# Graph layer with routed feed-forward on one core: first steps and last steps of the feed-forward stage rearranged, with pair 14 finished by ScalarE and GpSimd

## The chip, the core and the metric

The kernel runs on one core of a Trainium2 chip. Its engines are PE (TensorE), DVE (VectorE), ACT (ScalarE), POOL (GpSimd) and SP (SyncE, which issues the DMAs here). The metric is the time of one execution on the device in microseconds (us). All computation is in 32-bit floats.

## What is computed

The input x holds 32 graphs of 256 nodes with 128 features. A graph layer is added to x, and to that a feed-forward layer in which every graph is sent to 2 of 8 experts. Each expert is 128 to 256 to 128 wide. Cut to what matters here:

```python
logits = jnp.mean(x, axis=1) @ Wr + br                 # one row per graph
routing_weights = jax.nn.softmax(logits, axis=-1)
expected_loads = routing_weights.sum(axis=0) * (N / B)
scale = jnp.where(expected_loads > capacity, capacity / expected_loads, 1.0)
routing_weights = jax.nn.softmax(routing_weights * scale, axis=-1)
top_w, top_i = jax.lax.top_k(rw_tok, K)                # K = 2
top_w = jax.nn.softmax(top_w, axis=-1)
h = gelu(x @ W1[e] + b1[e]); y = h @ W2[e] + b2[e]     # for the two chosen e
out = _layer_norm(w_dense * y summed over e, + x)      # with gamma and beta
x = x + out
```

## The kernel before

The graphs go in 16 pairs (n = 0 to 15); a pair has two graphs g, and a graph two tiles of 128 nodes by 128 features. The order on every engine is written out by hand, and semaphores join the engines. Three stages follow one another: the graph layer, the routing, and the feed-forward stage. x stays in SBUF as x_sb and takes the result in place; u is the normalized input of the feed-forward stage.

**Routing.** DVE runs a chain of small steps on `route` and `small` (32 rows, one per graph); routing_steps counts them, and names such as RT_OFFSETS are its values. ACT takes two exponentials (L630 and L636: of the logits, then of the scaled weights less their maximum), copies the turned u of the last three pairs out of PSUM (L634), loads the GELU table (L638), copies the chosen experts' first weights into w1_sel (choose_w1, L644, one call for each graph) and takes one tanh of half the difference of the two best weights (L654), which gives the second softmax. PE spreads values over partitions with small products and runs products whose results nobody reads (stay_warm).

**Feed-forward stage.** PE does hidden(n, g) (12 products by the high and low halves of w1 and u over both chosen experts) and output(n, g) (8 products by w2, which the trace shows as 16 instructions). ACT takes the GELU of each graph (L666), then chooses w1 for a later graph; once a pair it copies the high halves of u (split_u, L600). POOL makes their low halves (L427), the scale of the layer norm (L279 and L281, the power -1/2 of the variance), and adds b2 to u (L480) and beta to x (L483). DVE weighs the two experts' outputs (weigh, L1047, two steps a graph), takes statistics (L1059) and averages (L1065), centres the sum in PSUM and multiplies it by gamma (centre, L1071), and writes x_sb = sum * rstd + x_sb (scaled_tile, L1079). PSUM banks 4 to 7 hold the outputs of pairs n and n+1 in turn, so output(n) waits for the rows of pair n-2.

Between the hidden products of pair 0 and those of pair 1, PE runs mix_routes: it spreads the two weights, turns the dense weights, and makes the products for b2. RT_B2 marks that the b2 rows are there. For it wait SP (it stores b2 and reads it back, spread over all partitions), POOL (all its work of this stage) and PE ahead of pair 2.

**Tail.** For pairs 14 and 15 DVE works by graph: graph_sum (weighing, statistics, averages), graph_centre, graph_rows. POOL takes their scale by graph (graph_scale, L287 and L290). SP stores pairs 0 to 13 whole (L360) and the last four graphs singly (L364) and waits for all stores.

## Time and profile before

| | us |
|---|---|
| median of 3 runs | 262.47 |
| lowest and highest | 255.21, 263.85 |
| the profiled execution | 255.17 |
| its span, first to last instruction | 253.1 |
| PE busy | 236.5 (93%) |
| DVE busy | 198.3 (78%) |
| ACT busy | 188.4 (74%) |
| POOL busy | 149.3 (59%) |
| mean granted clock of TensorE | 0.991 |

All times of instructions come from the profiled execution and count from the start of its span. A row of the timeline merges instructions of one line and shape that follow one another, so its duration can cover several. "DVE x_sb L1079" behind an arrow names what ended an engine's idle time. PEld is PE's loading of weights. The ends of PE's products are modelled.

### The profile page before, as it was taken

What the parts mean: (1) busy time and instruction counts of PE and PEld (TensorE: products, weight loads), DVE (VectorE), ACT (ScalarE), POOL (GpSimd) and SP (SyncE); (2) the same over time, 40 slices, a digit from 0 to 9 for tenths busy, and PEclk for the clock granted to TensorE, in tenths of its full rate; (3) what the DMA queues carried; (4) which work ended last, traced back from release to release, by engine and by line L of the source; (5) the groups of instructions that cost most, each with busy time, mean ns of one, the idle gap of its engine ahead of it and who ended that gap; (6) DMA issues with size and microseconds to landing.
All of it is one profiled execution on the core that took longest, in us unless ns stands there. A gap on an engine that the chain in (4) does not pass through costs nothing.

```text
span 253.1 us, 6284 instructions
## 1 busy us (share of the span) xinstructions
PE 236.5 (93%) x1739; PEld 222.1 (88%) x1740; DVE 198.3 (78%) x756; ACT 188.4 (74%) x452; POOL 149.3 (59%) x250
## 2 busy tenths in 40 slices
PE   6889999999899999999898999999999999999940
PEld 5778888889899999999886899999999999999940
DVE  3999999998662899999805248788888888888885
ACT  4589999998174257766868998888888888887310
POOL 5556555555000388787970247777777777777622
PEclk9999999999999999999999999999999999999996
DMA  4996000000000000000000161111111111111111
GB/s 140 353 352 281 1 0 3 0 0 4 0 0 4 0 0 3 0 1 4 0 0 3 37 256 44 44 41 41 41 41 41 41 41 39 37 35 40 38 62 43
DMA packets 10339, 13.38 MB, mean 53 GB/s; under 512 B 936, under 2 KB 9808, under 8 KB 9936
## 3 DMA queue, kind: packets, MB, share of 16 engines
q1 hardware_dynamic: 10320, 13.15, 15.0%
q8 instruction: 9, 0.15, 0.2%
q14 instruction: 10, 0.08, 0.1%
HBM read 8.93 MB, written 4.21 MB: 52 GB/s over the span
## 4 chain that ended last, share of the span: by engine, by line
PE 80%; DVE 10%; POOL 4%; issue 2%; DMA 1%; ACT 1%; DVEq 0%; SPq 0%; POOLq 0%
PE psum L1168 78%; POOL rstd L281 2%; PE psum L1327 2%; DMA edges_col_i<-in_edges_col 1%; DVE stats L305 1%; DVE stats L1059 1%; DVE psum L1047 1%; DVE part_sum L1047 1%; DVE psum L1071 1%; DVE x_sb L1079 1%; POOL u L480 0%; POOL x_sb L483 0%; DVE mean_var L311 0%; DVE mean_var L1065 0%; DVE u L756 0%
## 5 line engine op out<-in xcount | busy, mean ns | idle before, releaser
L1168 PE MATMUL psum<-w_sb,hT 128*128 x512 | 62.3, 275 | 0.1
L666 ACT ACTIVATE hT<-psum,b_sel 128x256 f32<-128x256 f32 x128 | 50.1, 473 | 14.6 <-PE psum L1168 13.5
L1168 PEld LDWEIGHTS psum<-w_sb,hT 128*128 128x128 f32 x512 | 59.9, 192 | 0.2 <-issue 0.2
L1168 PE MATMUL psum<-z_hi,w_sel 128*128 128x256 f32 x256 | 53.2, 291 | 0.0
L281 POOL TENSOR_TENSOR rstd<-var_eps,minus_half 128x4 f32<-128x4 f32 x46 | 48.2, 1049 | 3.6
L1168 PEld LDWEIGHTS psum<-z_hi,w_sel 128*128 128x128 f32 x256 | 41.6, 189 | 0.4 <-issue 0.3
L644 ACT CAST w_sel<-w_parts 128x512 fp32r x64 | 36.7, 635 | 0.0
L1168 PE MATMUL psum<-z_lo,w_sel 128*128 128x256 f32 x128 | 36.0, 281 | 0.0
L296 POOL TENSOR_TENSOR minus_mean<-mean_var,minus_one 128x4 f32<-128x4 f32 x32 | 6.4, 201 | 49.9 <-DVE mean_var L311 49.1
L427 POOL TENSOR_TENSOR z_lo<-edge_sb,z_hi 128x512 fp32r<-128x512 f32 x16 | 20.6, 1285 | 18.8 <-ACT z_hi L600 18.8
L1168 PE MATMUL psum<-spread,b_bc 128*128 128x256 f32 x128 | 30.4, 380 | 0.2 <-issue 0.2
L305 DVE BATCH_NORM_STATS2 stats<-x_sb 128x6 f32<-128x128 f32 (+1 forms) x128 | 27.4, 275 | 0.1
L483 POOL TENSOR_TENSOR x_sb<-x_sb,beta_sb 128x512 f32 (+1 forms) x16 | 20.5, 1284 | 11.3 <-DVE b_rows L1033 11.3
L1168 PE MATMUL psum<-w_sel,z_hi 128*128 128x512 f32 x64 | 26.6, 415 | 0.6 <-DVE z_lo L709 0.6
L1168 PEld LDWEIGHTS psum<-spread,b_bc 128*128 128x128 f32 x128 | 23.1, 190 | 2.8 <-issue 0.3
L1168 PE MATMUL psum<-w_sel,z_lo 128*128 128x512 f32 x64 | 25.2, 393 | 0.0
L1047 DVE SCALAR_TENSOR_TENSOR part_sum<-psum,weight_bc,u 128x256 f32<-128x256 f32 x32 | 15.4, 481 | 11.6 <-PE psum L1168 11.4
L1168 PEld LDWEIGHTS psum<-z_lo,w_sel 128*128 128x128 f32 x128 | 24.3, 190 | 0.0
L501 ACT ACTIVATE b_bc<-x_sb,shift,rstd 128x128 f32 (+1 forms) x48 | 20.3, 492 | 4.9 <-POOL shift L299 4.9
L1079 DVE SCALAR_TENSOR_TENSOR x_sb<-psum,rstd,x_sb 128x128 f32 (+1 forms) x64 | 18.2, 344 | 6.6 <-POOL rstd L281 5.0
L578 ACT COPY b_bc<-psum 128x512 f32<-128x512 f32 x16 | 9.4, 588 | 18.1 <-PE psum L1168 18.1
L1071 DVE SCALAR_TENSOR_TENSOR psum<-psum,mean_var,gamma_sb 128x128 f32<-128x128 f32 x64 | 19.7, 354 | 1.2
(170 smaller groups left out, 474.7 us busy)
## 6 DMA issues: line engine op xcount, KB each, us to landing
x_sb<-in_x SPq DMA_DIRECT2D x7, 512.0 KB, 8.7
out_y<-x_sb SPq DMA_DIRECT2D x14, 256.0 KB, 2.1
b_bc<-b_hbm SPq DMA_DIRECT2D x1, 1792.0 KB, 6.6
hT<-in_w SPq DMA_DIRECT2D x1, 1024.0 KB, 7.3
w_sb<-in_w SPq DMA_DIRECT2D x1, 1024.0 KB, 9.8
x_sb<-in_x SPq DMA_DIRECT2D x2, 256.0 KB, 3.8
out_y<-x_sb SPq DMA_DIRECT2D x4, 128.0 KB, 1.7
adj_sb<-in_adj SPq DMA_DIRECT2D x1, 256.0 KB, 4.8
```

The costliest lines, as they stand in the source:

```text
L281: nc.gpsimd.tensor_tensor(cut(rstd, s, T), cut(var_eps, s, T), minus_half[:, :], ALU.pow).then_inc(scale_ready, 1)
L305: last = nc.vector.bn_stats(cut(stats, s, T * 6, t * 6, 6), src[:, t * D:(t + 1) * D])
L427: nc.gpsimd.tensor_tensor(cut(uT_lo, s, G * N), cut(uT_sb, n, G * N), cut(uT_hi, s, G * N).bitcast(f32), ALU.subtract).then_inc(uT_lo_read ...
L483: nc.gpsimd.tensor_tensor(pair, pair, beta_sb[:].unsqueeze(1).to_broadcast([P, T, D]), ALU.add).then_inc(x_beta_ready, 1)
L501: last = nc.scalar.activation(cut(z, s * T + t, D), cut(x_sb, n, T * D, t * D, D), ACT.Identity, bias=cut(shift, s, T, t, 1), scale=cut(rs ...
L578: nc.scalar.copy(cut(yT, s, G * N), banks[s]).then_inc(y_copied, 1)
L644: last = nc.scalar.copy(cut(w1_sel, (s * G + g) * TOP + k, 2 * EW) .rearrange("p (h e) -> p h e", h=2), chosen)
L666: last = nc.scalar.activation(cut(hT, ((s * G + g) * TOP + k) * FC + c, N), banks[2 * g + k][:, c * N:(c + 1) * N], ACT.Gelu, bias=b1_sel[ ...
L1047: nc.vector.scalar_tensor_tensor(out=part if k == 0 else src, in0=src, scalar=cut(weight_bc, n, G * TOP, g * TOP + k, 1), in1=cut(u, n, T ...
L1071: last = nc.vector.scalar_tensor_tensor(out=summed(s, t), in0=summed(s, t), scalar=cut(mean_var, s, 2 * T, 2 * t, 1), in1=gamma_sb[:], op0 ...
L1079: return nc.vector.scalar_tensor_tensor(out=tile, in0=summed(s, t), scalar=cut(rstd, s, T, t, 1), in1=tile, op0=ALU.mult, op1=ALU.add)
L1168: return nc.tensor.matmul(out_, lhsT, rhs, start=start, stop=stop)
```

## The change

- ACT: the table load stands directly behind the first exponential, ahead of the three copies. The second exponential becomes tanh(v/2), and DVE makes exp(v) = (1 + tanh) / (1 - tanh) from it with three steps and sums with a fourth. The tanh of the difference and the third choice of w1 move behind the GELU of graph (0, 0); the fourth choice stands behind the GELU of graph (0, 1).
- PE: output(0, 0) comes directly behind the hidden products of pair 0, then the first two steps of mix_routes (spread_routes), hidden(1, 0), the rest of mix_routes, output(0, 1), hidden(1, 1).
- POOL: the additions of b2 and beta for pair 15 come before the scale of pair 13. It makes the shift (-mean * rstd) for the graphs of pair 14, multiplies the first of them by gamma and adds it to x_sb.
- ACT, behind its last GELU, writes sum * rstd + shift for the four tiles of pair 14 from PSUM to u.
- DVE centres pair 14 no more and writes none of its rows. It does the multiplication by gamma and the addition for the second graph of pair 14 (128x256 each). The rows of pair 13 stand behind both weighings of graph (14, 0), and not between them.
- SP stores the first graph of pair 14 when POOL is done, then the first graph of pair 15, the second of pair 14 and the second of pair 15.

The diff, without the new semaphores' declaration:

```diff
@@ -359,10 +361,18 @@
                              cut(x_sb, n, T * D).rearrange("p (b k) -> p b k", b=G)).then_inc(result_stored, 16)
-            for b in range(B - 2 * G, B):
-                sp.wait_ge(result_ready, NP - 2 + b - (B - 2 * G) + 1)
+            def store_graph(b):
                 sp.dma_start(out[b].rearrange("(p c) d -> p (c d)", p=P),
                              cut(x_sb, b, C * D)).then_inc(result_stored, 16)
+            sp.wait_ge(pool_result_ready, 1)
+            store_graph(B - 2 * G)
+            sp.wait_ge(result_ready, NP - 2 + 1)
+            store_graph(B - 2)
+            sp.wait_ge(result_ready, NP - 2 + 2)
+            store_graph(B - 2 * G + 1)
+            sp.wait_ge(result_ready, NP - 2 + 3)
+            store_graph(B - 1)
             sp.wait_ge(result_stored, 16 * (NP - 2 + 2 * G))
...
@@ -458,31 +468,66 @@
+            def add_b2(n):
+                if isinstance(n, int) and n == FIRST:
+                    pool.wait_ge(b2_in, 16)
+                if not isinstance(n, int) or n >= FIRST:
+                    b2_pair = cut(b2_bc, n, G * D).rearrange("p (g d) -> p g d", g=G)
+                    u_pair = cut(u, n, T * D).rearrange("p (g c d) -> p g c d", g=G, c=C)
+                    nc.gpsimd.tensor_tensor(u_pair, u_pair, b2_pair.unsqueeze(2).to_broadcast([P, G, C, D]),
+                                            ALU.add).then_inc(u_b2_ready, 1)
+            def add_beta(n):
+                pair = cut(x_sb, n, T * D).rearrange("p (t d) -> p t d", t=T)
+                nc.gpsimd.tensor_tensor(pair, pair, beta_sb[:].unsqueeze(1).to_broadcast([P, T, D]),
+                                        ALU.add).then_inc(x_beta_ready, 1)
             def turn(i, r):
...
                 if live(i - 3):
-                    n, s = i - 3, (r + 1) % 2
-                    if isinstance(n, int) and n >= NP - 2:
-                        for g in range(G):
-                            pool.wait_ge(means_ready, 2 * NP + G * n + g + 1)
-                            graph_scale(pool, n, s, g, 2 * NP + NP - 2 + G * (n - (NP - 2)) + g)
-                    else:
-                        pool.wait_ge(means_ready, 2 * NP + G * n + G)
-                        layer_norm_scale(pool, n, s, 2 * NP)
+                    pool.wait_ge(means_ready, 2 * NP + G * (i - 3) + G)
+                    layer_norm_scale(pool, i - 3, (r + 1) % 2, 2 * NP)
                 if live(i - 1):
-                    n = i - 1
-                    if isinstance(n, int) and n == FIRST:
-                        pool.wait_ge(b2_in, 16)
-                    if not isinstance(n, int) or n >= FIRST:
-                        b2_pair = cut(b2_bc, n, G * D).rearrange("p (g d) -> p g d", g=G)
-                        u_pair = cut(u, n, T * D).rearrange("p (g c d) -> p g c d", g=G, c=C)
-                        nc.gpsimd.tensor_tensor(u_pair, u_pair, b2_pair.unsqueeze(2).to_broadcast([P, G, C, D]),
-                                                ALU.add).then_inc(u_b2_ready, 1)
-                    pair = cut(x_sb, n, T * D).rearrange("p (t d) -> p t d", t=T)
-                    nc.gpsimd.tensor_tensor(pair, pair, beta_sb[:].unsqueeze(1).to_broadcast([P, T, D]),
-                                            ALU.add).then_inc(x_beta_ready, 1)
-            turns(pool, 3, turn)
+                    add_b2(i - 1)
+                    add_beta(i - 1)
+            for i in range(4):
+                turn(i, i % 2)
+            with pool.Fori(2, NP // 2) as j:
+                turn(2 * j, 0)
+                turn(2 * j + 1, 1)
+            add_b2(NP - 1)
+            add_beta(NP - 1)
+            pool.wait_ge(means_ready, 2 * NP + G * (NP - 3) + G)
+            layer_norm_scale(pool, NP - 3, 1, 2 * NP)
+            def graph_shift(g):
+                mean = cut(mean_var, 0, 2 * T).rearrange("p (t k) -> p t k", k=2)[:, g * C:(g + 1) * C, 0]
+                nc.gpsimd.tensor_tensor(cut(minus_mean, 0, T, g * C, C), mean, minus_one[:, 0:C],
+                                        ALU.mult).then_inc(last_shift_steps, 1)
+                pool.wait_ge(last_shift_steps, 2 * g + 1)
+                pool.wait_ge(scale_ready, 2 * NP + NP - 2 + g + 1)
+                nc.gpsimd.tensor_tensor(cut(shift, 0, T, g * C, C), cut(minus_mean, 0, T, g * C, C),
+                                        cut(rstd, 0, T, g * C, C), ALU.mult).then_inc(last_shift_steps, 1)
+            for g in range(G):
+                pool.wait_ge(means_ready, 2 * NP + G * (NP - 2) + g + 1)
+                graph_scale(pool, NP - 2, 0, g, 2 * NP + NP - 2 + g)
+                graph_shift(g)
+            rows = cut(u, NP - 2, T * D, 0, C * D).rearrange("p (c d) -> p c d", c=C)
+            pool.wait_ge(u_normed, 1)
+            nc.gpsimd.tensor_tensor(rows, rows, gamma_sb[:].unsqueeze(1).to_broadcast([P, C, D]),
+                                    ALU.mult).then_inc(u_gamma_ready, 1)
+            pool.wait_ge(u_gamma_ready, 1)
+            graph = cut(x_sb, NP - 2, T * D, 0, C * D)
+            nc.gpsimd.tensor_tensor(graph, graph, cut(u, NP - 2, T * D, 0, C * D),
+                                    ALU.add).then_inc(pool_result_ready, 1)
+            for g in range(G):
+                pool.wait_ge(means_ready, 2 * NP + G * (NP - 1) + g + 1)
+                graph_scale(pool, NP - 1, 1, g, 2 * NP + NP - 2 + G + g)
...
@@ -629,13 +674,13 @@
                                  accum_out=small[:, 1:2]).then_inc(routing_exps, 1)
+            nc.scalar.preload_act_table(ACT.Gelu)
             for n in range(NP - LAST, NP):
...
             act.wait_ge(routing_steps, RT_BELOW)
-            nc.scalar.activation(route[:, 9 * X:10 * X], route[:, 8 * X:9 * X], ACT.Exp,
-                                 accum_out=small[:, 4:5]).then_inc(routing_exps, 1)
-            nc.scalar.preload_act_table(ACT.Gelu)
+            nc.scalar.activation(route[:, 9 * X:10 * X], route[:, 8 * X:9 * X], ACT.Tanh,
+                                 scale=0.5).then_inc(routing_exps, 1)
...
@@ -647,15 +692,14 @@
             act.wait_ge(routing_steps, RT_OFFSETS)
-            for m in range(G + 1):
-                choose_w1(m // G, m % G, load_offsets(ACTIVATION, m, 1))
-                if m == 0:
-                    act.wait_ge(routing_steps, RT_DIFF)
-                    nc.scalar.activation(small[:, 9:10], small[:, 8:9], ACT.Tanh).then_inc(routing_exps, 1)
+            for g in range(G):
+                choose_w1(0, g, load_offsets(ACTIVATION, g, 1))
             act.wait_ge(routing_steps, RT_B1)
...
                 more = 2 if not isinstance(n, int) else min(NP - 1 - n, 2)
+                if isinstance(n, int) and n == 0:
+                    first = load_offsets(ACTIVATION, G, 1)
                 if more:
...
@@ -668,8 +712,14 @@
                     last.then_inc(gelu_ready, 1)
-                    if g == 0 and more:
+                    if g == 0 and isinstance(n, int) and n == 0:
+                        act.wait_ge(routing_steps, RT_DIFF)
+                        nc.scalar.activation(small[:, 9:10], small[:, 8:9], ACT.Tanh).then_inc(routing_exps, 1)
+                        choose_w1(1, 0, first)
+                    elif g == 0 and more:
                         choose_w1((s + 1) % 2, 1, offsets[0:TOP])
+                    if g == 1 and isinstance(n, int) and n == 0:
+                        choose_w1(1, 1, offsets[0:TOP])
                 if more == 2:
...
@@ -680,6 +730,14 @@
                 turn(n, n % 2)
+            for g in range(G):
+                act.wait_ge(last_shift_steps, 2 * g + 2)
+                for c in range(C):
+                    t = g * C + c
+                    last = nc.scalar.activation(cut(u, NP - 2, T * D, t * D, D),
+                                                banks[4 + g][:, (C + c) * D:(C + c + 1) * D], ACT.Identity,
+                                                bias=cut(shift, 0, T, t, 1), scale=cut(rstd, 0, T, t, 1))
+                last.then_inc(u_normed, 1)
...
@@ -1003,6 +1061,11 @@
             dve.wait_ge(routing_exps, 2)
+            chain(nc.vector.tensor_scalar(col(10), col(9), -1.0, 1.0, ALU.mult, ALU.add), routing_steps, rt)
+            chain(nc.vector.reciprocal(col(10), col(10)), routing_steps, rt)
+            chain(nc.vector.scalar_tensor_tensor(out=col(9), in0=col(9), scalar=1.0, in1=col(10), op0=ALU.add,
+                                                 op1=ALU.mult), routing_steps, rt)
+            chain(nc.vector.tensor_reduce(small[:, 4:5], col(9), AX.X, ALU.add), routing_steps, rt)
             chain(nc.vector.reciprocal(small[:, 5:6], small[:, 4:5]), routing_steps, rt, False)
...
@@ -1122,15 +1185,15 @@
-            def graph_sum(n, g, between=None):
+            def graph_sum(n, g, after=None):
...
                 weigh(n, g, n % 2, 0)
-                if between is not None:
-                    between()
                 dve.wait_ge(part_ready, G * n + g + 1)
                 weigh(n, g, n % 2, 1)
+                if after is not None:
+                    after()
                 dve.wait_ge(sum_ready, G * n + g + 1)
...
@@ -1143,7 +1206,7 @@
-                dve.wait_ge(centred_ready, G * n + g + 1)
+                dve.wait_ge(centred_ready, G * (n - 1) + g + 1)
                 dve.wait_ge(scale_ready, 2 * NP + NP - 2 + G * (n - (NP - 2)) + g + 1)
...
@@ -1151,14 +1214,19 @@
             graph_sum(NP - 2, 0, lambda: scaled_rows(NP - 3, 1))
-            graph_centre(NP - 2, 0)
-            graph_sum(NP - 2, 1, lambda: graph_rows(NP - 2, 0))
-            graph_centre(NP - 2, 1)
-            graph_rows(NP - 2, 1)
+            graph_sum(NP - 2, 1)
             graph_sum(NP - 1, 0)
...
             graph_sum(NP - 1, 1)
+            dve.wait_ge(u_normed, G)
+            rows = cut(u, NP - 2, T * D, C * D, C * D)
+            nc.vector.tensor_tensor(rows.rearrange("p (c d) -> p c d", c=C), rows.rearrange("p (c d) -> p c d", c=C),
+                                    gamma_sb[:].unsqueeze(1).to_broadcast([P, C, D]),
+                                    ALU.mult).then_inc(u_gamma_last, 1)
             graph_rows(NP - 1, 0)
+            dve.wait_ge(u_gamma_last, 1)
+            graph = cut(x_sb, NP - 2, T * D, C * D, C * D)
+            nc.vector.tensor_tensor(graph, graph, rows, ALU.add).then_inc(result_ready, 1)
             graph_centre(NP - 1, 1)
...
@@ -1415,13 +1483,16 @@
-            def mix_routes():
+            def spread_routes():
...
                                     ident[0:B, 0:B]).then_inc(routing_products, 1)
+            def mix_routes():
                 pe.wait_ge(routing_steps, RT_MIXED)
...
@@ -1471,9 +1542,15 @@
             pe.wait_ge(w2_in, 16)
-            turn(0, 0)
+            offsets = load_offsets(TENSOR, 0)
+            for g in range(G):
+                hidden(0, 0, g)
+            output(0, 0, 0, offsets)
+            spread_routes()
+            hidden(1, 1, 0)
             mix_routes()
-            turn(1, 1)
+            output(0, 0, 1, offsets)
+            hidden(1, 1, 1)
             pe.wait_ge(routing_steps, RT_B2)
...
@@ -1505,12 +1582,12 @@
 RT_TURNED = 16
-RT_DIFF = 19
-RT_B1 = 20
-RT_WEIGHTS = 23
-RT_DENSE = 25
-RT_MIXED = 27
-RT_B2 = 28
+RT_DIFF = 23
+RT_B1 = 24
+RT_WEIGHTS = 27
+RT_DENSE = 29
+RT_MIXED = 31
+RT_B2 = 32
...
```

## Rows read from the trace of the kernel before

**Rows 1.** The page's chain that ended last, share of the span by engine.

```profile
PE 80%; DVE 10%; POOL 4%; issue 2%; DMA 1%; ACT 1%; DVEq 0%; SPq 0%; POOLq 0%
```

**Rows 2.** Busy time by stretch: PE, PEld, DVE, ACT, POOL, granted clock, DMA, GB/s.

```profile
131.00:132.00 1.00, 0.65 (x8) 0.58 (x8) 0.26 (x2) 0.55 (x2) 0.24 (x1) 1.00 0.00 0
...
150.00:200.00 50.00, 50.00 (x438) 50.00 (x437) 40.88 (x158) 44.21 (x102) 38.17 (x39) 1.00 0.11 37
...
244.00:253.00 9.00, 0.00 (x0) 0.00 (x0) 6.10 (x22) 0.00 (x0) 2.00 (x5) 0.75 0.13 45
```

**Rows 3.** Timeline of ACT, 129 to 140 us: start, duration, operation, count, idle before.

```profile
129.91 1.64 ACT L593 ACTIVATE u<-x_sb,shift,rstd 128x128 f32<-128x128 f32 x4
...
134.00 1.07 ACT L634 COPY edge_sb<-psum 128x512 f32<-128x512 f32 x2 [0.87 <-PE psum L1327]
...
135.27 1.28 ACT L638 ACT_TABLE_LOAD   x1
136.57 1.14 ACT L644 CAST w_sel<-w_parts 128x512 fp32r x2
137.61 0.20 ACT L654 ACTIVATE small<-small 32x1 f32<-32x1 f32 x1
...
139.79 1.53 ACT L666 ACTIVATE hT<-psum,b_sel 128x256 f32<-128x256 f32 x4
```

**Rows 4.** Timeline of PE, 136 to 150 us.

```profile
136.78 1.13 PE L1168 MATMUL psum<-count_row,ones 128*128 128x256 f32 x4
137.81 0.36 PE L1168 MATMUL psum<-z_hi,w_sel 128*128 128x256 f32 x1
...
140.84 0.43 PE L1168 MATMUL psum<-spread_w,ones 32*128 32x64 f32 x2
...
141.67 1.48 PE L1168 MATMUL psum<-biases_sb,expertT 8*32 8x128 f32 x10 [0.37 <-DVE expertT L1029]
...
149.54 0.36 PE L1168 MATMUL psum<-z_hi,w_sel 128*128 128x256 f32 x1
```

**Rows 5.** Timeline, 10 to 16 us: two products of whole tiles on DVE.

```profile
11.47 0.69 DVE L709 TENSOR_TENSOR z_lo<-b_bc,z_hi 128x512 fp32r<-128x512 f32 x1
...
12.71 0.28 DVE L784 TENSOR_TENSOR u<-nets_sb,a_sb 128x128 f32<-128x128 f32 x1
```

**Rows 6.** Timelines of ACT and of PE's weight loads, 239 to 243 us.

```profile
239.79 1.57 ACT L666 ACTIVATE hT<-psum,b_sel 128x256 f32<-128x256 f32 x4 [1.65 <-PE psum L1168]
...
241.59 1.86 PEld L1168 LDWEIGHTS psum<-w_sb,hT 128*128 128x128 f32 x16 [0.24 <-issue]
```

**Rows 7.** Timeline of POOL: its first addition after the routing, and the tail.

```profile
142.53 1.28 POOL L483 TENSOR_TENSOR x_sb<-x_sb,beta_sb 128x512 f32<-128x512 f32 x1 [11.29 <-DVE b_rows L1033]
...
236.46 0.20 POOL L279 TENSOR_TENSOR var_eps<-mean_var,ln_eps 128x4 f32<-128x4 f32 x1 [2.65 <-DVE mean_var L1065]
236.74 1.02 POOL L281 TENSOR_TENSOR rstd<-var_eps,minus_half 128x4 f32<-128x4 f32 x1
...
238.97 1.28 POOL L483 TENSOR_TENSOR x_sb<-x_sb,beta_sb 128x512 f32<-128x512 f32 x1
...
240.54 0.71 POOL L290 TENSOR_TENSOR rstd<-var_eps,minus_half 128x2 f32<-128x2 f32 x1
```

**Rows 8.** Timeline of DVE: the first result rows of the feed-forward stage.

```profile
154.17 1.13 DVE L1079 SCALAR_TENSOR_TENSOR x_sb<-psum,rstd,x_sb 128x128 f32<-128x128 f32 x4 [0.43 <-issue]
```

**Rows 9.** Timeline of DVE in the tail, 237 to 251 us.

```profile
237.85 1.13 DVE L1079 SCALAR_TENSOR_TENSOR x_sb<-psum,rstd,x_sb 128x128 f32<-128x128 f32 x4 [0.43 <-issue]
...
240.22 0.62 DVE L1071 SCALAR_TENSOR_TENSOR psum<-psum,mean_var,gamma_sb 128x128 f32<-128x128 f32 x2
...
244.30 0.61 DVE L1079 SCALAR_TENSOR_TENSOR x_sb<-psum,rstd,x_sb 128x128 f32<-128x128 f32 x2 [0.49 <-DVE psum L1071]
244.83 0.48 DVE L1047 SCALAR_TENSOR_TENSOR part_sum<-psum,weight_bc,u 128x256 f32<-128x256 f32 x1
...
250.16 0.61 DVE L1079 SCALAR_TENSOR_TENSOR x_sb<-psum,rstd,x_sb 128x128 f32<-128x128 f32 x2
```

2 lines of the change are left out of this document (added).

## The prediction

> **What bounds the kernel now.** I read the page first: the slices show PE busy almost throughout, and the chain of waits runs through PE for 80% of the span [rows 1]. The table of stretches says where that is not so: in the feed-forward loop PE is busy for the whole of 50.00 us against 40.88 for DVE and 44.21 for ACT, in the last 9.00 us PE does nothing and DVE works 6.10 us, and before the loop there are short holes (0.65 busy in one microsecond) [rows 2]. So there are two places where an edit can pay: the routing steps ahead of the loop, as far as PE really stands still there, and the tail, where DVE alone sets the end. In the loop PE is the bound; ACT, DVE and POOL can be late there by what they idle per pair before anyone notices. The timelines of the engines give the steps one by one. The granted clock of TensorE is 1.00 in all the stretches shown in which PE works, so its upper level of 2.4 GHz.
>
> **Part 1: the table load and the tanh.** Now ACT does the last two row copies from 134.00, then the second exponential, the table load from 135.27 for 1.28 us, and the first w1 copies from 136.57 [rows 3]. After the edit the load is issued behind the first exponential and falls, for about 0.9 us of its 1.28, into the time in which ACT waits for PE's transposes; the three copies then end near 135.55 instead of 135.1, the 32x8 tanh (about 0.2, an estimate from the gap between the last copy and the load) near 135.8, and the first choice of w1 can start near 135.9, up to 0.6 us earlier. Nobody uses that 0.6: PE runs two warm-up products (four instructions) from 136.78 that end at 137.91, and the first hidden product follows in their stream at 137.81 [rows 4]. The warm-up products are untouched, so the first hidden product of pair 0 stays at 137.81. The load of the offsets into registers ahead of the w1 copies has no row of its own; if it took a whole microsecond behind the tanh, the copies would end at about 137.9 and PE would be 0.2 to 0.3 late. I take 0, with 0 to +0.3. DVE gets four added steps of 8 columns, 0.2 each by my estimate; even at 0.69, the price of a step of 512 columns [rows 5], the difference of the weights is there before 139.5. Behind them on DVE stands the copy of b1, which the first GELU reads at 139.5; the second tanh, which reads the difference, now comes after that GELU, near 141. Cost 0.
>
> The Trainium skill (ScalarE: Activation LUTs, What ACT_TABLE_LOAD costs) says that a switch of table set costs a load of about 1283 ns and then a drain of about 1380 ns. The trace has the first number, and no trace of the second: the casts start 0.02 us after the load. By the rule the load would end near 135.3, the copies near 136.9 and the first w1 copies near 138.2, and PE would start about 0.6 us late.
>
> **Part 2: order of the first steps.** Before, ACT copies three w1 choices before the first GELU, which starts at 139.79 [rows 3]; PE does hidden(0,0), hidden(0,1), then from 140.84 the weights' spread and a transpose, waits for DVE, and from 141.67 the bias products to about 143.1; then hidden(1,0), output(0,0), hidden(1,1), output(0,1), and hidden(2,0) starts at 149.54 [rows 4]. In steps: one hidden of a graph is about 1.5 us, one output 1.71, the spread and transpose 0.4, the wait 0.4, the bias products 1.4.
> After: hidden(0,0) ends near 139.45, and ACT, with only two choices before it, starts its GELU at 139.5 and ends at about 141.05. PE's weight load followed the end of such a GELU by 0.23 us in the tail (239.79 + 1.57 = 241.36, load at 241.59, its product 0.1 later) [rows 6], so output(0,0) starts at 141.4 where PE has been free since 140.8: a new wait of 0.6. Against it the old wait of 0.4 goes, since the spread now stands 1.7 us behind the tanh's GELU and the bias products another 1.5 behind the spread. The sum: 141.4 + 1.7 (output) + 0.4 (spread) + 1.5 (hidden) + 1.4 (bias products) + 1.7 (output) + 1.5 (hidden) = 149.6, against 149.54. The first steps bring nothing: I take +0.1, with -0.4 to +1.0.
> What is late next: the bias products start at 145.0 instead of 141.67, 3.3 us later, and with them the b2 rows. SyncE's two DMAs of b2 wait there, and so does POOL, whose first addition starts at 142.53 today [rows 7] and would start near 145.9. Behind it POOL has the addition of beta (1.28) and the low half of pair 2 (1.28), done near 148.4, and PE wants it at 149.6. ACT comes to the high halves of pair 3 some 1.8 us late, so POOL makes the scale of pair 0 near 155.5 and DVE's first rows, now at 154.17 [rows 8], come at 155.5 to 156.6. PE's output(2,0) needs them; it stands one pair (6.4) and one hidden (1.5) behind 149.6, at 157.5. A margin of 0.9 remains, and ACT's 5.8 us of idle time in the 50.00 of the loop [rows 2] brings the lag back in three or four pairs. I cost it at 0; if the cover fails, the price is what the lag exceeds it by, up to 1 us.
>
> **Part 3: pair 14.** Today DVE finishes pair 14 itself. In the tail it does the rows of pair 13 at 237.85, for which it waits 0.43, two centrings of pair 14 (0.62 each) and two row steps (0.61 each, the second with 0.49 of waiting) and reaches the first weighing of graph (15,0) at 244.83 [rows 9]. That product of PE is ready long before: it ends when the weight load of the last group starts, at about 241.6 [rows 6]. The edit takes the two centrings and the two row steps off (2 x 0.62 + 2 x 0.61 = 2.46), the wait of 0.49, and puts a weighing (0.4) into the wait for pair 13: 3.35. 244.83 - 3.35 = 241.5, so DVE meets the end of PE's product and starts at about 241.65: 3.2 saved. From there everything until the last rows at 250.16 is as before, save two added steps of 128x256 from SBUF. Such a step isn't in the trace; a tensor_tensor of 128x128 took 0.28 and one of 128x512 took 0.69 [rows 5], so each lies between, and by interpolation at 0.4; two with overlap 0.7 (range 0.5 to 1.0). Net -2.5, range -2.0 to -2.9.
> Is the cover there? POOL has pair 15's two additions in front of the scale of pair 13 now. It was idle 2.65 us ahead of that scale, and the two additions take 2.5, so it still makes the scale at about 236.74; then it is free at 237.76 instead of 240.25 [rows 7]. POOL for graph (14,1): averages near 241.45, addition, power 0.71, two small steps, shift near 242.95. ACT is free from 241.36; two Identity steps of 128x128 take about 0.9 (four took 1.64) [rows 3], so it is done near 243.9, and DVE wants it at about 245.6: 1.7 spare. POOL's own finish of graph (14,0) is two steps of half of 1.28, about 1.4 in all, from 242.95 to 244.35; the scale of graph (15,0) then is there at 245.4 and DVE reads it at 245.9. That 0.5 is the thinnest cover of the tail. Of the added waits, ACT's have nothing behind them; behind POOL's wait for ACT's first half stand its two steps and the scales of pair 15, and behind DVE's wait for both halves stands all of its last work. The stores are still four of 128 KB, the last behind DVE's last step; SyncE waits for POOL's graph first, which is the earliest.
>
> **The sum.** +0.1 - 2.5 = -2.4. The profiled execution took 255.17 us, its span 253.1 with 2.07 around it; that becomes 252.8 and a span of 250.7, 0.9% less. The median of the runs shown, 262.47, lies 7.3 above the profiled one, which is near the lowest (255.21). The trace does not show what the other two runs did in addition, so I leave that distance as it is: 262.47 - 2.4 = 260.1.
>
> **The rivals.**
> 1. The forecast, -1.8 to -3.3: chance 0.65.
> 2. The late b2 rows stop PE once: the rows of pair 0 come after 157.5 or the low half of pair 2 after 149.6. Both margins are about 1 us, and my starts carry errors of 0.3 each. It gives back 0.5 to 2: about -1.4 in all, 253.8 for the profiled one. Chance 0.15.
> 3. The load brings a drain. For it: nothing in the rows. It gives 0.6 back: -1.8. Chance 0.03. That is what the rule of ScalarE: Activation LUTs in the Trainium skill would do.
> 4. The new path of pair 14 is slower than DVE was. It starts to cost when POOL or ACT is over 0.5 us later than I have it and takes the whole gain at 3: -1 to 0. Chance 0.07.
> 5. The other side. PE stands still for 0.6 before output(0,0) and its granted clock falls to 1.2 GHz: each microsecond of work then costs one more, and from 2.4 us of such work on the kernel is slower than before; a pair at that clock (6.4) gives +4. Against it: the clock was 1.00 around the present holes of 0.35 and more in one microsecond [rows 2]. Chance 0.03.
> 6. PE starts on time and never waits for the first GELU, or DVE's tail packs better: -3.3 to -4.5. Chance 0.07.
>
> A measurement of this kernel can tell about 2% (5 us) from no change. No case but a part of 5 and an unforeseen size of 6 reaches that; because the runs shown are spread over 8.6 us I keep more on both sides than the cases alone give: faster 0.12, same 0.84, slower 0.04. The range has to hold the median, which can come out at the low or at the high group of runs: low 251.7 (255.2 less 3.5), high 262.2 (the case of almost no gain at the present median). For the profiled execution alone it is 251.9 to 254.2.
>
> **What would show it.** In the profile after: first hidden product still near 137.8; GELU of graph (0,0) near 139.5 and a wait of PE near 140.8; hidden(2,0) within 0.4 of 149.5; no idle time of PE in the loop; DVE's first rows near 155.5; the first weighing of graph (15,0) near 241.7 and released by PE, not by DVE's own queue; DVE's last step over at about 248.3 instead of 250.8. I am wrong if hidden(2,0) starts a microsecond off 149.5, if PE idles in the loop, or if DVE in the tail is released by ACT or POOL.

## The result, and the profile after

| us | before | changed |
|---|---|---|
| median, 21 runs each | 255.47 | 257.86 |
| lowest, highest | 254.75, 264.62 | 252.21, 260.33 |
| profiled execution that came with the result, span | 255.17, 253.1 | 257.86, 255.9 |
| mean granted clock of TensorE in it | 0.991 | 0.967 |

The ratio of the executions without a large fall of the clock, the changed kernel to the one before, is 0.9896 with a 95% interval of 0.9865 to 0.9927: 2.7 us less (1.9 to 3.4). In either kernel a part of the executions takes 1 to 10 us more because the granted clock of TensorE falls for a while; the ratio leaves out those that lie over 1.5% above the fastest, and the medians of all runs do not. Of the changed kernel 14 of 21 executions took 257.4 us or more (mean granted clock 0.951 to 0.967, against 0.990 to 0.996 in the other seven), of the kernel before 6 of 21 took 262 or more. So the middle execution lies in the upper group of the one and in the lower group of the other. That is why the median rose by 2.4 us while the kernel itself became 2.7 us shorter. Where the clock falls is visible in the profile of the changed kernel. First the clock in the slices of its page, each a fortieth of the span:

```profile
PEclk9999999999999999999855999999999999999997
```

Then stretches of the same execution (columns as in [rows 2]):

```profile
122.00:124.00 2.00, 1.95 (x18) 1.72 (x16) 1.81 (x9) 1.86 (x7) 1.84 (x5) 1.00 0.00 0
124.00:126.00 2.00, 1.25 (x12) 1.28 (x13) 1.93 (x12) 2.00 (x8) 1.84 (x5) 1.00 0.00 0
126.00:128.00 2.00, 2.00 (x9) 1.82 (x10) 0.08 (x2) 1.48 (x8) 1.77 (x6) 0.56 0.00 0
...
138.00:140.00 2.00, 2.00 (x11) 1.45 (x10) 0.93 (x8) 1.57 (x3) 0.00 (x0) 0.52 0.00 0
140.00:142.00 2.00, 1.90 (x14) 1.20 (x12) 1.75 (x11) 1.20 (x4) 0.00 (x0) 1.00 0.00 0
```

The columns behind the length are the busy times of PE, PEld, DVE, ACT and POOL, then the granted clock. PE is busy 1.25 of 2 us at 124 to 126 and then runs at the lower level, 1.2 GHz, until shortly before 140, although it is busy again. The fall starts 11 us ahead of the first changed instruction (the table load, at 137.59 in this execution), in a part in which both kernels run the same program; only its last 2 us run past that load. To see the change itself I needed an execution at the full clock; the first experiment is that, and its profile stands here for the profile after. Its span is 250.3 us and its time 252.25. PE's router product starts at 131.40 in it and at 131.59 before, a shift that was there long before the change, so I give the first steps as distances from that product where a tenth counts.

Timeline of PE in the changed kernel at the full clock, to set against [rows 4]:

```profile
136.58 1.13 PE L1236 MATMUL psum<-count_row,ones 128*128 128x256 f32 x4
137.40 0.44 PE L1236 MATMUL psum<-z_hi,w_sel 128*128 128x256 f32 x1
...
140.89 2.05 PE L1236 MATMUL psum<-w_sb,hT 128*128 x16 [0.31 <-ACT hT L710]
142.87 0.43 PE L1236 MATMUL psum<-spread_w,ones 32*128 32x64 f32 x2
...
144.88 1.48 PE L1236 MATMUL psum<-biases_sb,expertT 8*32 8x128 f32 x10
...
151.06 1.95 PE L1236 MATMUL psum<-w_sb,hT 128*128 x16
```

The last row is output(1,0). It stands 19.66 us behind the router product; before, it is 19.46 behind:

```profile
131.59 0.20 PE L1168 MATMUL psum<-router_sb,usum 128*32 128x8 f32 x2 [0.35 <-DVE usum L949]
...
151.05 1.95 PE L1168 MATMUL psum<-w_sb,hT 128*128 x16
```

The first steps thus cost 0.2 us. The new wait for the GELU is in the third row of the changed kernel, marked with ACT's line.

Timeline of ACT, to set against [rows 3]:

```profile
132.49 1.28 ACT L677 ACT_TABLE_LOAD   x1
133.78 1.56 ACT L680 COPY edge_sb<-psum 128x512 f32<-128x512 f32 x3
135.22 0.20 ACT L682 ACTIVATE route<-route 32x8 f32<-32x8 f32 x1
136.20 2.18 ACT L689 CAST w_sel<-w_parts 128x512 fp32r x4 [0.78 <-DVE route L1066]
139.19 1.57 ACT L710 ACTIVATE hT<-psum,b_sel 128x256 f32<-128x256 f32 x4 [0.80 <-PE psum L1236]
```

The tanh is over at 135.42, the offsets were written by 135.31, and still the first copy of w1 starts only at 136.20. The row names DVE's L1066 as the releaser, but ACT waits for nothing of it; what stands between the tanh and the copy in ACT's program is the load of two offsets into registers. The experiments below come back to that.

The lag that the late b2 rows bring, POOL's first addition and DVE's first rows [rows 7, 8]:

```profile
145.75 1.27 POOL L484 TENSOR_TENSOR x_sb<-x_sb,beta_sb 128x512 f32<-128x512 f32 x1 [14.75 <-DVE b_rows L1096]
```

```profile
155.65 1.13 DVE L1142 SCALAR_TENSOR_TENSOR x_sb<-psum,rstd,x_sb 128x128 f32<-128x128 f32 x4 [2.12 <-POOL rstd L283]
...
241.59 0.48 DVE L1110 SCALAR_TENSOR_TENSOR part_sum<-psum,weight_bc,u 128x256 f32<-128x256 f32 x1 [0.22 <-PE psum L1236]
...
245.71 0.39 DVE L1223 TENSOR_TENSOR u<-u,gamma_sb 128x256 f32<-128x256 f32 x1
246.02 0.60 DVE L1142 SCALAR_TENSOR_TENSOR x_sb<-psum,rstd,x_sb 128x128 f32<-128x128 f32 x2
246.54 0.42 DVE L1229 TENSOR_TENSOR x_sb<-x_sb,u 128x256 f32<-128x256 f32 x1
246.87 0.61 DVE L1134 SCALAR_TENSOR_TENSOR psum<-psum,mean_var,gamma_sb 128x128 f32<-128x128 f32 x2
247.52 0.61 DVE L1142 SCALAR_TENSOR_TENSOR x_sb<-psum,rstd,x_sb 128x128 f32<-128x128 f32 x2
```

DVE waits 2.12 us for the scale of pair 0, and PE doesn't notice: it is busy for all of the 50.00 us from 150 to 200 here too. In the tail the first weighing of graph (15,0) is at 241.59 and released by PE, where it was 244.83 [rows 9], and the last step ends at 248.13 instead of 250.77.

What ACT and POOL do for pair 14 meanwhile:

```profile
242.90 0.81 ACT L737 ACTIVATE u<-psum,shift,rstd 128x128 f32<-128x128 f32 x2 [0.82 <-POOL shift L513]
```

```profile
242.82 0.73 POOL L522 TENSOR_TENSOR u<-u,gamma_sb 128x256 f32<-128x256 f32 x1
243.63 0.72 POOL L526 TENSOR_TENSOR x_sb<-x_sb,u 128x256 f32<-128x256 f32 x1
244.31 0.19 POOL L289 TENSOR_TENSOR var_eps<-mean_var,ln_eps 128x2 f32<-128x2 f32 x1
244.58 0.71 POOL L292 TENSOR_TENSOR rstd<-var_eps,minus_half 128x2 f32<-128x2 f32 x1
```

ACT is done at 243.71, DVE asks for it at 245.71. The scale of graph (15,0) is ready at 245.29 and read at 246.02.

### The profile page after: what moved, and what is told of

Its sections match the earlier page's. It is cut to its first block, busy times and chain, and to the rows that moved or that the text cites. A ratio compares the mean times of both kernels' runs of the same rounds, so it can differ in the third digit from the quotient of the medians.

```text
span 255.9 us, 6291 instructions
## 1 busy us (share of the span) xinstructions
PE 243.2 (95%) x1739; PEld 227.8 (89%) x1740; DVE 196.8 (77%) x754; ACT 189.8 (74%) x455; POOL 151.3 (59%) x256
## 4 chain that ended last, share of the span: by engine, by line
PE 85%; DVE 7%; POOL 3%; issue 1%; DMA 1%; ACT 1%; POOLq 0%; SPq 0%; DVEq 0%; ACTq 0%
PE psum L1236 82%; PE psum L1395 2%; POOL rstd L283 2%; DMA edges_col_i<-in_edges_col 1%; DVE stats L307 1%; ACT hT L710 0%; DVE mean_var L313 0%; DVE u L814 0%; DVE stats L1122 0%; DVE psum L1110 0%; ACT b_bc L546 0%; DVE psum L1134 0%; DVE part_sum L1110 0%; POOL shift L301 0%; DVE w_sel L829 0%
## 5 line engine op out<-in xcount | busy, mean ns | idle before, releaser
L1142 DVE SCALAR_TENSOR_TENSOR x_sb<-psum,rstd,x_sb 128x128 f32 (+1 forms) x60 | 17.0, 343 | 7.2 <-POOL rstd L283 7.2
L1134 DVE SCALAR_TENSOR_TENSOR psum<-psum,mean_var,gamma_sb 128x128 f32<-128x128 f32 x60 | 18.5, 354 | 1.2
## 6 DMA issues: line engine op xcount, KB each, us to landing
out_y<-x_sb SPq DMA_DIRECT2D x14, 256.0 KB, 2.1
x_sb<-in_x SPq DMA_DIRECT2D x2, 256.0 KB, 4.0
adj_sb<-in_adj SPq DMA_DIRECT2D x1, 256.0 KB, 5.0
```

The source lines that it names most:

```text
L1134: last = nc.vector.scalar_tensor_tensor(out=summed(s, t), in0=summed(s, t), scalar=cut(mean_var, s, 2 * T, 2 * t, 1), in1=gamma_sb[:], op0 ...
L1142: return nc.vector.scalar_tensor_tensor(out=tile, in0=summed(s, t), scalar=cut(rstd, s, T, t, 1), in1=tile, op0=ALU.mult, op1=ALU.add)
```

## The experiments

Two theories. One: the sum of the prediction holds (first steps about nothing, tail -2.5), and what lies between the medians is TensorE's clock, which falls behind waits of PE in a part that the change doesn't touch. The rival to its first half: the first steps cost a microsecond or more, or bring one, and the tail makes up the rest. The rival to its second half: the clock falls by itself, whatever PE does.

**The changed kernel again**, no edit.

> The changed kernel as it is, to see it at the full clock. The profile that came with the result shows TensorE's granted clock at 0.50 from 126 to 139 us, ahead of every changed instruction. Theory (the sum of the prediction holds, and the distance between medians is that clock): with the clock at 1.00 the span is about 250.7 us, hidden(2,0) starts within 0.4 us of 149.5, PE waits about 0.6 us ahead of output(0,0), the first weighing of graph (15,0) starts near 241.7, and the execution takes 252.5 to 253.0, 2.4 us less than before. Rival (the first steps cost over a microsecond, and the tail gives more than 3.5): hidden(2,0) starts after 150.5.

Measured: median 252.73 of 6 runs, ratio 0.9891 (0.9873 to 0.9909), which is 2.8 us. The rows are those above. All the marks came within 0.4 us of the forecast (the span is 250.3 for 250.7, the wait ahead of output(0,0) 0.3 for 0.6), and the rival falls.

**Either half alone.** `front_only` has the hunks of the table load, the tanh, the w1 choices and PE's order; `tail_only` has those of pair 14.

> Only the first steps of the feed-forward stage are changed (table load, tanh in place of the exponential, the order of w1 choices and of PE's first products); pair 14 is finished as before. Theory: +0.1 us against the kernel before, between -0.4 and +0.6, since PE's first hidden product stays behind its warm-up products and the wait of 0.4 for DVE is replaced by one of 0.6 for the GELU. Rival (the earlier table load pays): -0.6 us or more, hidden(2,0) at 148.9 or earlier.

> Only pair 14 is finished in the new way; the first steps are those of before. Theory: -2.5 us against the kernel before (-2.0 to -2.9), DVE's last step over at about 248.3 instead of 250.8. Rival (the gain of the whole change comes half from the first steps): -1.5 us or less.

Measured: front_only 0.9998 (0.9961 to 1.0035), so 0.0 us, between -1.0 and +0.9; tail_only 0.99 (0.9873 to 0.9926), -2.6 us, between -1.9 and -3.2. The span of tail_only's profile is 250.0, three tenths under that of the whole change. The gain is the tail's alone. The interval of front_only leaves room for its forecast of +0.1 and against its rival of -0.6 it decides only together with the rows: output(1,0) stands 19.66 behind the router product in front_only, as in the whole change, and 19.46 behind in tail_only, as before.

**The early table load without the new order.**

```diff
-                    if g == 0 and isinstance(n, int) and n == 0:
-                        act.wait_ge(routing_steps, RT_DIFF)
...
-            output(0, 0, 0, offsets)
-            spread_routes()
-            hidden(1, 1, 0)
+            turn(0, 0)
             mix_routes()
-            output(0, 0, 1, offsets)
-            hidden(1, 1, 1)
+            turn(1, 1)
```

> The changed kernel with the order of the w1 choices and of PE's first products put back to that of before: of the first steps only the early table load and the tanh in place of the exponential remain; pair 14 as changed. Register theory (the offsets' load into ACT's registers, hidden behind the table load before, now stands alone for about 0.8 us and eats most of what the early load brings): the first w1 copy starts 4.8 us behind PE's router product (4.98 before), the first hidden product 6.0 behind it (6.22 before), hidden(2,0) 17.7 to 17.8 (17.95 before, 18.10 changed). Rival (the early load gives its whole 0.6): first w1 copy 4.4 behind, hidden(2,0) 17.4 or less.

PE's and then ACT's timeline of this kernel (its clock fell from 126 to 129, ahead of these rows):

```profile
133.15 0.20 PE L1231 MATMUL psum<-router_sb,usum 128*32 128x8 f32 x2 [0.35 <-DVE usum L1002]
...
139.20 0.39 PE L1231 MATMUL psum<-z_hi,w_sel 128*128 128x256 f32 x1
...
150.97 0.36 PE L1231 MATMUL psum<-z_hi,w_sel 128*128 128x256 f32 x1
```

```profile
136.97 0.20 ACT L682 ACTIVATE route<-route 32x8 f32<-32x8 f32 x1
137.96 1.14 ACT L689 CAST w_sel<-w_parts 128x512 fp32r x2 [0.78 <-DVE route L1061]
```

The first copy is 4.81 behind the router product, the first hidden product 6.05, hidden(2,0) 17.82: the register theory's numbers, and not the 4.4 and 17.4 of the rival. The load of the table was issued 2.6 us earlier than before, and the copies start 0.2 us earlier. The same 0.78 us between tanh and copy is here again, and there is none between the load and the copy where the load stands last [rows 3]: there the registers can have been filled while the table was loading. That it is the register load was not isolated by an edit of its own; it is what is left in that place. It need not begin at the tanh's end: counted from the moment when DVE has written the offsets, the copy starts 0.89 us later in all three kernels with the early table load (135.31 to 136.20 in the changed one, 137.07 to 137.96 here, 135.87 to 136.76 in front_only). If that is the limit, no earlier table load could bring the copies more than these 0.2 us.

**The new order without the early load.**

```diff
-            nc.scalar.preload_act_table(ACT.Gelu)
...
-            nc.scalar.activation(route[:, 9 * X:10 * X], route[:, 8 * X:9 * X], ACT.Tanh,
-                                 scale=0.5).then_inc(routing_exps, 1)
+            nc.scalar.activation(route[:, 9 * X:10 * X], route[:, 8 * X:9 * X], ACT.Exp,
+                                 accum_out=small[:, 4:5]).then_inc(routing_exps, 1)
+            nc.scalar.preload_act_table(ACT.Gelu)
```

> The changed kernel with the exponential and the late table load of before: of the first steps only the new order of the w1 choices and of PE's first products remains; pair 14 as changed. Times behind PE's router product. Register theory (the early load brings about 0.2 us, the order costs as much): first w1 copy at 4.95 to 5.0, first hidden product at 6.2, output(1,0) at 19.8 to 19.9 (19.45 before, 19.66 changed). Rival (the order is what costs nothing and the early load costs): output(1,0) at 19.5.

```profile
131.42 0.20 PE L1231 MATMUL psum<-router_sb,usum 128*32 128x8 f32 x2 [0.35 <-DVE usum L1007]
...
136.61 1.30 PE L1231 MATMUL psum<-count_row,ones 128*128 128x256 f32 x4
137.59 0.58 PE L1231 MATMUL psum<-z_hi,w_sel 128*128 128x256 f32 x1
...
152.42 1.84 PE L1231 MATMUL psum<-w_sb,hT 128*128 x15
```

The first hidden product is 6.17 behind (6.2 expected) and ACT's first copy, at 136.40, 4.98. Here the profile names what the hidden product waits for, in the load of its weights:

```profile
137.59 0.29 PEld L1231 LDWEIGHTS psum<-z_hi,w_sel 128*128 128x128 f32 x1 [0.25 <-ACT w_sel L689]
```

In the others it starts as far behind ACT's first w1 copy: 1.24 us before, 1.20 in the changed kernel, 1.24 in table_only, 1.19 here. For output(1,0), 21.0 behind, the experiment is inconclusive: the granted clock was 0.50 in the stretch from 138 to 140, right where it was to be read. The price of the order is therefore only known from the difference of the other two: output(1,0) is 19.33 behind in table_only (152.48), with the old order, and 19.66 with the new one, so 0.3 us.

**The cover of POOL's path.**

```diff
+            for g in range(G):
+                spare = cut(b2_bc, (NP - 2) * G + g, D).unsqueeze(1).to_broadcast([P, C, D])
+                nc.gpsimd.tensor_tensor(u[:, g * C * D:(g + 1) * C * D].rearrange("p (c d) -> p c d", c=C),
+                                        spare, spare, ALU.mult)
             for g in range(G):
                 pool.wait_ge(means_ready, 2 * NP + G * (NP - 1) + g + 1)
```

> The changed kernel with two added products of 128x256 on POOL (results unread, 0.73 us each) ahead of the scale of graph (15,0), to measure the cover there: the scale is ready at 245.3 and DVE reads it at 246.0. Theory (a cover of 0.7 us): the tail becomes 1.45 - 0.7 = 0.7 to 0.8 us longer, DVE is released by POOL's rstd. Rival (the scale of graph (15,1), which is delayed too, sets the end instead): 1.2 us or more. If nothing waits there: 0.

Timelines of POOL and DVE in that kernel:

```profile
245.59 1.18 POOL L530 TENSOR_TENSOR u<-b_bc 128x256 f32<-128x256 f32 x2
...
247.00 0.96 POOL L292 TENSOR_TENSOR rstd<-var_eps,minus_half 128x2 f32<-128x2 f32 x1
```

```profile
245.27 0.48 DVE L1114 SCALAR_TENSOR_TENSOR part_sum<-psum,weight_bc,u 128x256 f32<-128x256 f32 x1
...
247.00 0.39 DVE L1227 TENSOR_TENSOR u<-u,gamma_sb 128x256 f32<-128x256 f32 x1
248.05 0.61 DVE L1146 SCALAR_TENSOR_TENSOR x_sb<-psum,rstd,x_sb 128x128 f32<-128x128 f32 x2 [0.65 <-issue]
...
249.55 0.61 DVE L1146 SCALAR_TENSOR_TENSOR x_sb<-psum,rstd,x_sb 128x128 f32<-128x128 f32 x2
```

From the weighing of graph (15,1) to the last row step it is 4.28 us here and 3.54 in the changed kernel (243.98 to 247.52): 0.74 longer. The two steps took 1.18 and not 1.46, and the power behind them 0.96 instead of 0.71, 1.4 in all; 1.4 less the cover of 0.7 is the 0.74. The row names no releaser for DVE's wait of 0.65, but DVE starts at 248.05, 0.09 behind the end of POOL's power (247.96), so the theory's releaser fits and is not named. The lowest time is 253.12 against 252.19, on different chips. The cover exists, it is about 0.7 us, and past it every tenth counts.

**One unread product in the wait near 124 us**, in the changed kernel and in the one before:

```diff
             pe.wait_ge(v_copied, NP)
+            stay_warm(1, banks[0])
             sum_rows(NP - 3)
```

> The changed kernel with one more product whose result nobody reads (256 columns, two instructions), put into the wait of 0.8 us that PE has near 124 us, ahead of the row sums of pair 13. Theory W (the granted clock falls because PE stands still there): the median of the runs falls to that of the undisturbed ones, 252.5 to 253.0, and all or nearly all executions have a mean granted clock of 0.99 or more. Rival W2 (the fall has nothing to do with that wait): the undisturbed executions are the same as those of the changed kernel within 0.3 us, and about half of all executions still take 257 to 260 us.

> The kernel before, with the one product more (256 columns, result unread) in PE's wait near 124 us, and nothing of the change. Theory W (the large fall of the granted clock starts at that wait, in either kernel): the executions of 261 to 265 us, 12 of 23 of the kernel before on the last chip, disappear or become rare, and the median comes to 255 to 258.5. Rival W2 (they are rarer with the extra product only together with the change): about half the executions still take 261 us or more.

PE's timeline of the changed kernel with it; the wait was 0.8 us:

```profile
124.08 0.60 PE L1236 MATMUL psum<-count_row,ones 128*128 128x256 f32 x2
124.94 0.61 PE L1236 MATMUL psum<-shift,ones 128*128 128x2 f32 x4 [0.27 <-POOL shift L301]
```

Of 12 executions of the changed kernel none took over 256.01 (without the product 14 of 21 took 257.4 or more with the result, and 2 of 6 took 259 or more on the same chip), seven took 252.6 to 254.03 and five 255.5 to 256.01; their median is 253.88, over the 253.0 of the theory. Of 12 of the kernel before (median 254.87, beside it 257.16 without the product) three took 257.5 to 257.8, one took 260.08 and none more, where the kernel without the product took 262 or more in 9 of 20 on the same chip. So the large falls do start at that wait, in either kernel (but for the one of 260.08, which nothing here explains), and the rival that the clock falls by itself falls. But theory W, that nearly all would be undisturbed, holds only in part: smaller falls remained. The profile of the kernel before with the product, an execution of 257.81, shows where:

```profile
134.00:135.00 1.00, 0.59 (x4) 0.29 (x2) 0.90 (x8) 1.00 (x4) 0.00 (x0) 1.00 0.00 0
...
137.00:138.00 1.00, 1.00 (x6) 0.70 (x5) 0.34 (x3) 1.00 (x3) 0.00 (x0) 0.68 0.00 0
138.00:139.00 1.00, 1.00 (x6) 1.00 (x6) 0.43 (x3) 1.00 (x3) 0.00 (x0) 0.50 0.06 16
...
142.00:143.00 1.00, 0.63 (x5) 0.42 (x5) 0.31 (x2) 1.00 (x4) 0.00 (x0) 1.00 0.00 0
...
144.00:145.00 1.00, 1.00 (x7) 0.84 (x6) 0.56 (x1) 1.00 (x4) 1.00 (x1) 0.60 0.07 16
145.00:146.00 1.00, 1.00 (x7) 1.00 (x7) 0.73 (x2) 1.00 (x3) 0.02 (x1) 0.50 0.16 43
```

There are two: one behind the waits of the routing, and one behind the wait of 0.37 us ahead of the bias products, at 142.88 here.

**A second product**, ahead of the spread of the indices.

> The changed kernel with two such products: the one near 124 us and a second behind the last transposes of the routing, where PE waits 0.4 us for the spread of the indices. Theory (the executions that still took 255.5 to 256.0 with one product have their fall of the clock in the holes of the routing): none over 254.5, the median 252.6 to 253.2; the second product itself costs 0.1 to 0.2 us. Rival (that fall comes elsewhere): 3 or more of 12 still take 255.5 us or more.

Measured, 7 runs: two at 252.29, four at 253.6 to 254.16, one at 256.13. The theory's 254.5 was passed by one. The profile has the fall from 133 to about 136.5, now behind the two waits of 0.35 us that end at 131.33 and 132.90 and still were there. The numbers are between theory and rival: the fall seems to have become shorter and not rarer (5 of 7 executions at 253.6 or more, where it was 7 of 12 with one product).

**Products in every wait from 124 to 136 us**, with the changed kernel, with the old order of the first steps, and with the kernel before (the one near 124 us is as above):

```diff
+            def half_warm(n):
+                for _ in range(n):
+                    mm(banks[0][:, 0:P], ones[:], count_row[:, 0:P])
+
+            half_warm(2)
...
+            half_warm(2)
             pe.wait_ge(routing_steps, RT_PROBS)
...
+            half_warm(2)
             pe.wait_ge(routing_steps, RT_SPREAD)
...
+            half_warm(1)
             pe.wait_ge(routing_steps, RT_HOTS)
```

> The changed kernel with unread products in every wait that PE has between 124 and 136 us: one of 256 columns near 124, two of 128 ahead of the router product, two ahead of the routing's sums, two ahead of the spread of the indices, one ahead of the turned indices. Theory (each fall of the granted clock follows one of these waits; with one product the falls after 131 remained): at least 10 of 12 executions stay at a mean granted clock of 0.988 or more, the median is 252.5 to 253.2, none over 256; the products delay the routing by 0.2 to 0.5 us in all. Rival (falls come anyway): as with two products, four or more of 12 with a fall of more than a microsecond.

> The same products in the kernel with pair 14 as changed, the early table load and tanh, but the first products of PE and the w1 choices in the order of before. Theory: 0.2 to 0.3 us less than the last one at the undisturbed clock (252.1 to 252.5), since the wait for the first GELU is gone. Rival (the order matters for the clock: the wait of 0.4 us behind the transpose lets it fall more often): more disturbed executions than with the changed order.

> The kernel before with the unread products in PE's waits between 124 and 136 us, and nothing of the change. Theory (the waits, not the change, make the difference between the medians): all or nearly all executions between 254.9 and 256.0, none over 258, while the kernel before beside it shows its usual 261 to 265 in a third to a half. Rival (only the changed kernel is cured): two or more executions over 261.

| us | runs | median | lowest to highest | executions with a fall |
|---|---|---|---|---|
| changed, all waits filled | 6 | 252.78 | 252.53 to 253.03 | 0 |
| changed, old order of the first steps, filled | 6 | 253.11 | 252.27 to 253.87 | 3 |
| before, filled | 12 | 256.6 | 254.7 to 257.03 | 7 |
| before, as it is, beside the first two | 11 | 257.3 | 254.55 to 264.18 | 6 |
| before, as it is, beside the third | 18 | 258.26 | 254.95 to 264.12, one of 618.92 | 10 |

The falls are counted by the times. The execution of 618.92 us had a mean granted clock of 1.00 and belongs to neither group; nothing here explains it.

For the changed kernel the theory holds, on six runs instead of the twelve that it spoke of: ratio 0.9902 (0.9866 to 0.9938) with the products counted, and no execution over 253.03. The product rows cost it 0.3 to 0.4 us (lowest time 252.53 against 252.19, span 250.7 against 250.3). It is the only version of which no execution shows a fall: its median is 4.5 us under that of the kernel before on the same chip (252.78 to 257.3), while its undisturbed time is no better than that of the change alone. For the old order of the first steps the theory's time (252.1 to 252.5) holds for three executions and its rival, more disturbed ones, for the other three. With the kernel before the executions from 261 up are gone, as the theory said, but 7 of 12 are at 256.6 to 257.0, over the 256.0 that it gave. The stretches of its profile show the wait that is left, ahead of the bias products, which only the old order has:

```profile
141.00:142.00 1.00, 0.68 (x6) 0.39 (x4) 0.31 (x2) 1.00 (x3) 0.00 (x0) 1.00 0.00 0
...
143.00:144.00 1.00, 1.00 (x7) 0.88 (x7) 0.42 (x1) 1.00 (x4) 1.00 (x1) 0.75 0.07 16
144.00:146.00 2.00, 2.00 (x12) 2.00 (x11) 0.87 (x2) 1.66 (x4) 0.45 (x2) 0.50 0.47 186
```

Old order: 10 of 18 executions over their undisturbed fellows by 1.3 to 1.8 us; new order: none of 6. The profiles say the same: of the six kernels with the old order three show a fall between 142 and 148 us (before_warm, before_warm3, table_warm3), and of the eight with the new order none, the clock is 1.00 there in all. That the new order is what prevents it fits the rows, but the counts are small, and the new order has a wait of 0.3 of its own (for the GELU), so it stays a likely reading.

## Why the prediction was right and where it was wrong

**Bound and place.** Right: the gain came from the tail, where DVE alone set the end (tail_only -2.6, front_only 0.0).

**Part 1, the early table load.** The result (0 for PE) is right to 0.2 us, two terms inside were not. The first w1 copy was to come up to 0.6 us earlier and came 0.2 earlier, since a gap of 0.78 stands ahead of it, by elimination the load of the offsets, for which I had put nothing and kept a microsecond as the bound. And "Nobody uses that 0.6" was wrong: I took the modelled end of the warm-up products (137.91) for what holds the first hidden product back, but it follows ACT's first w1 copy by 1.2 us in all four kernels read for it, so PE gained the 0.2 that the copies gained. How early the warm-up products would let it start is not measured; 0.8 us behind their own start (136.58 to 137.40) is the earliest seen. That the sum still came out near 0 is owed to two wrong terms, a copy hardly earlier and a PE that does use it, which is luck. The drain that the Trainium skill gives (ScalarE: Activation LUTs, What ACT_TABLE_LOAD costs) is not in these traces: the load ends at 133.77 and the next copy starts at 133.78. Rival 3 is out.

**Part 2, the order.** Forecast +0.1, measured +0.2 for all first steps together; of these the order alone is +0.3 and the early load -0.1. PE waited 0.31 ahead of output(0,0) for 0.6: it started 9.5 us behind the router product, where 141.4 meant 9.8, but it took 2.0 us from its start to the spread's instead of the 1.7 of an output that follows another product without a wait. The two errors cancel, which was luck. The lag came as written: POOL at 145.75 for 145.9, DVE's rows at 155.65 for 155.5, and no idle time of PE in the loop. Rival 2 is out. So is rival 5 in its place: six profiles show the wait for the first GELU, and the clock behind it is 1.00 in all.

**Part 3, pair 14.** Right in every step: first weighing of (15,0) at 241.59 for 241.65, two added steps 0.39 and 0.42 (0.4 each), end of DVE's last step 248.13 for 248.3, ACT ready at 243.71 for 243.9, POOL's scale at 245.29 for 245.4. Alone it measured -2.6 for -2.5. Rival 4 is out; its cover was 0.7, not 0.5.

**The sum.** -2.4 forecast, -2.7 measured without the large falls, inside the -1.8 to -3.3 of case 1, and 252.25 for 252.8 in the execution at the full clock.

**The step that failed** is the one from there to the time of the usual run: "The trace does not show what the other two runs did in addition, so I leave that distance as it is: 262.47 - 2.4 = 260.1." It carried a distance between executions over to the changed kernel as if it were a term of the sum. Measured were 255.47 before and 257.86 changed: the median moved up by 2.4 where it was to move down by 2.4, and it lies inside the wide range only because the range was drawn to hold either group of runs. The 7.3 us were no constant of the kernel. They were falls of TensorE's clock, which happen in a part of the executions and start at PE's waits near 124 and from 131 to 136 us, with the old order also at the one near 142. Three runs had shown two of them. With the wait near 124 filled the executions from 261 up are gone in the kernel before, and those from 257.4 up in the changed one. What could have been seen: the spread of 8.6 us of the three runs against a profiled clock of 0.991, and a stretch of PE with 1.42 of 2 us busy near 124, in the trace of before. I had looked at waits there for their length only. I also argued in rival 5 that the clock stays up because it was 1.00 around the holes in the one trace I had; the executions show that the same holes let it fall in about half of them. The rival had the cost right (work at 1.2 GHz) and the place wrong.

Open: why one execution falls at a wait and the next does not; whether the change makes the large falls more frequent (14 of 21 executions with the result at 257.4 or more against 6 of 21 at 262 or more, but 2 of 6 against 12 of 23 in the later comparison), so that the rise of the median may be chance; and why they end at 259 to 260 with the change and at 262 to 264 before, which is more than the 2.7 us between the kernels. For the last the fall near 142, which only the old order showed, is a candidate: between the start of the bias products and output(1,0) the kernel before needs 9.38 us, and 10.87 in before_warm, where the clock falls there. It fits that the three long executions of tail_only, with the old order, lie 9 to 10 us above its undisturbed ones (261.4 to 262.3 against 252.3) and the one of front_only, with the new order, 6.4 above (261.62 against 255.2). No execution of over 258 us was profiled, so it is not shown.

## What to carry to other kernels

When the end of a kernel belongs to one engine alone, count what the others idle there: the layer norm of one pair, for the most part moved to ACT and POOL, was worth 2.6 us because each had 0.7 us or more to spare when its result was asked for. An instruction moved into idle time gives back only what was not hidden beneath it: ask what else ran in its shadow, register loads too. And when the runs of one kernel lie in groups, look at the granted clock by stretch before adding a distance between runs to a forecast; unread products in PE's waits can be worth as much for the usual run as the edit under study: one of them took the median of the kernel before from 257.16 to 254.87 us on the same chip. For the changed kernel the medians are 257.86 (21 runs) and 252.73 (6 runs) without and 252.78 (6 runs) with all waits filled, on different chips, so there the count of long executions, 16 of 27 against none of 6, says more than the medians.

## What the runs showed of the hardware that I had not expected

- After a wait of 0.8 us the clock fell to 1.2 GHz in the profiled execution of the changed kernel, and it stayed there from 126 to just before 140 us with PE busy nearly throughout. In another execution of the same program, with the same wait, it stayed at 1.00 (after_again). One product of 0.6 us in the wait removed the large falls.
- Between ACT's tanh and its first w1 copy, where its program has only the load of two offsets into registers, 0.78 to 0.80 us passed in all kernels with the early table load (changed, front_only, table_only), and nothing where the table load ran there. That the registers are the cause is what is left, and not shown by an edit.
- Two of POOL's small steps were longer beside a DVE product whose two inputs are in SBUF: in pool_late the power took 0.96 instead of 0.71 us when both started at 247.00, in the changed kernel the addition of epsilon 0.28 instead of 0.19 beside DVE's step at 245.71. The Trainium skill says that such a DVE instruction contends with a GpSimd instruction that reads SBUF (SBUF — State Buffer, Who interferes with whom); the trace agrees in part, with 0.1 and 0.25 us: the power at 246.24 in the changed kernel took its usual 0.69 us, although DVE's addition of two tiles in SBUF ran from 246.54 beside it.
